# Two attention and mixture-of-experts layers on one core: four row scatters in flight, sixteen a round, and shared weights loaded in attention 1

### What is the reference?

```python
x = x + _L0_attn_ref(_layernorm(x), ...)
x = x + _L0_ffn_ref(_layernorm(x), ...)
x = x + _L1_attn_ref(_layernorm(x), ...)
x = x + _L1_ffn_ref(_layernorm(x), ...)

def _L1_ffn_ref(...):        # T = 2048 tokens in all, H = 256, E = 32, K = 8, I = 128, SI = 256
    scores = jax.nn.sigmoid(x @ router_w)
    # the top 4 of 8 groups of experts by their two best scores + bias, then the top K experts in them
    _, top_k_index = jax.lax.top_k(masked, K)
    tkw = take(scores, top_k_index); tkw = tkw / tkw.sum(-1, keepdims=True) * ROUTED_SCALE
    # each chosen expert: silu(x @ w_gate) * (x @ w_up) @ w_down, weighted by tkw and summed over the K
    shared = jax.nn.silu(x @ sw_gate) * (x @ sw_up) @ sw_down
    return routed + shared
```

### What does the change do?

There are now four semaphores for the scatters instead of two, so that in `finish` a scatter waits for the one four places earlier. In attention's rounds up to round 8 every step issues two scatters (before: two in even steps, one in odd ones); the later rounds still issue one a step. That makes 96 scatters in `attention` and 32 in `finish`. The shared expert's weights (0.79 MB) get their own buffer that lives through `attention` 1, are loaded at its start, and are no longer loaded in `finish`.

```diff
+IN_FLIGHT = 4
...
         @block.sync
         def _(sp):
             sp.wait_ge(env["late_loaded"], 16 * env["late_count"])
+            if front is not None:
+                sp.dma_start(front["ws"][:], front["w_shared"].rearrange("h p n -> p h n")).then_inc(shared_loaded, 16)
+                sp.wait_ge(shared_loaded, 16)
...
                     if front is not None and (i, j) >= (4, 4):
-                        for _ in range(2 if i <= B and j % 2 == 0 else 1):
+                        for _ in range(2 if i <= B else 1):
...
-        in_=front["rows"][:, t], in_offset=None).then_inc(front["scattered"][n % 2], 16)
+        in_=front["rows"][:, t], in_offset=None).then_inc(front["scattered"][n % IN_FLIGHT], 16)
...
-        ws = sb("ws", [P, 2, WCOLS])
...
-            sp.dma_start(ws[:], w_shared.rearrange("h p n -> p h n")).then_inc(shared_loaded, 16)
...
             for n in range(front["scattered_count"], K * NT):
-                wait(pool, front["scattered"][n % 2], 16 * (n // 2))
+                wait(pool, front["scattered"][n % IN_FLIGHT], 16 * (n // IN_FLIGHT))
                 scatter_rows(nc, front, layer, n)
-            for i in range(2):
-                pool.wait_ge(front["scattered"][i], 16 * K * NT // 2)
+            for landed in front["scattered"]:
+                pool.wait_ge(landed, 16 * K * NT // IN_FLIGHT)
...
-                if i == 0:
-                    pe.wait_ge(shared_loaded, 16)
...
-                     "scattered": [late.enter_context(nc.semaphore(f"scattered{i}")) for i in range(2)]}
+                     "scattered": [late.enter_context(nc.semaphore(f"scattered{i}")) for i in range(IN_FLIGHT)],
+                     "ws": sb("f_ws", [P, 2, WCOLS], F32, late), "w_shared": dram[1]["shared"]}
```

More of the change, by code:

```diff
@@ L411, in attention @@
         f_placed = sem("f_placed")
+        shared_loaded = sem("shared_loaded")
         bias_hi_done = sem("bias_hi_done")
@@ L1662, in finish @@
     ones_r = env["ones_r"]
-    const, xT, cum = moe["const"], front["xT"], front["cum"]
-    w_all, w_shared = dram["experts"], dram["shared"]
+    const, xT, cum, ws = moe["const"], front["xT"], front["cum"], front["ws"]
+    w_all = dram["experts"]
     E, K, NB = EXPERTS[layer], TOPK[layer], block_count(layer)
@@ L1701, in finish @@
         ps_r = pb("ps_r", [P, 512])
-        shared_loaded = sem("shared_loaded")
         wres_loaded = sem("wres_loaded")
```

### What does the profiler show before the change?

The page is one execution under the profiler, slowest core; times in us unless marked ns, Lnnn a source line. Parts: engine busy times, 40 slices in busy tenths (PEclk is TensorE's granted clock), DMA queues, the critical chain, the costliest instruction groups (busy, mean ns, idle before and its releaser), DMA issues. The chain is left out here.

```text
span 1224.2 us, 22115 instructions
## 1 busy us (share of the span) xinstructions
PE 904.8 (74%) x5927; PEld 705.0 (58%) x5927; DVE 697.1 (57%) x2692; ACT 461.6 (38%) x1164; POOL 625.1 (51%) x878
## 2 busy tenths in 40 slices
PE   0678888886886994378888897449149999999900
PEld 0456666654653883256666665325038888888800
DVE  4588888853642555466777665413015555555568
ACT  1336566642101441256655434101014444444400
POOL 2646665532163563337467668724726666656610
PEclk9769889987687997559888677569569999999955
DMA  9200000002323453100001112376335555555378
GB/s 301 103 2 1 1 2 2 2 2 108 125 95 111 142 157 105 51 1 2 2 28 61 61 71 83 118 289 266 123 118 175 175 181 178 167 171 178 105 286 332
DMA packets 72791, 136.99 MB, mean 112 GB/s; under 512 B 13102, under 2 KB 51421, under 8 KB 70624
## 3 DMA queue, kind: packets, MB, share of 16 engines
q1 hardware_dynamic: 51840, 85.15, 21.1%
q0 software_dynamic: 17632, 46.73, 10.8%
q10 hardware_dynamic: 3200, 3.70, 0.9%
HBM read 79.15 MB, written 62.39 MB: 116 GB/s over the span
## 5 line engine op out<-in xcount | busy, mean ns | idle before, releaser
L2019 POOL DMA_INDIRECT parts<-e_y,e_dest x206 | 202.6, 984 | 164.4 <-issue 120.0
L1914 PE MATMUL e_ps_u<-wres,e_xT 128*128 x824 | 214.1, 383 | 0.0
L961 DVE CUSTOM_DVE_ANT_0 a_masked<-a_ring,a_ahead 128x128 f32<-128x128 f32 (+1 forms) x512 | 152.1, 353 | 76.9 <-PE a_ring L551 75.8
L1249 POOL TENSOR_SCALAR_AFFINE_SELECT a_probs<-a_probs 128x256 f32<-128x256 f32 x256 | 108.6, 447 | 149.4 <-ACT a_probs L781 148.6
L1914 PEld LDWEIGHTS e_ps_u<-wres,e_xT 128*128 128x128 f32 x824 | 157.8, 192 | 21.9 <-issue 0.8
L1333 POOL DMA_INDIRECT rows<-f_rows,f_place_at x128 | 124.7, 974 | 70.2 <-DMA rows<-f_rows,f_place_at 42.6
L1984 DVE TENSOR_TENSOR e_hid<-e_act_out,e_ps_u 128x128 f32<-128x128 f32 x206 | 59.5, 289 | 145.2 <-PE e_ps_h L1922 83.4
L781 ACT ACTIVATE a_probs<-a_ring 128x768 f32<-128x768 f32 x128 | 104.7, 818 | 72.6 <-PE a_ring L575 71.4
L1955 ACT ACTIVATE e_act_out<-e_ps_u 128x128 f32<-128x128 f32 x206 | 57.1, 277 | 176.5 <-PE e_ps_u L1914 176.5
L1927 PE MATMUL e_ps_y<-wres,e_hT 128*128 x412 | 123.5, 382 | 0.1
L1906 PE MATMUL e_ps_x<-ident,e_xg 128*128 128x128 f32 x412 | 80.2, 277 | 52.5 <-DMA e_xg<-rows 52.5
(11 more groups left out here) (284 smaller groups left out, 2024.5 us busy)
## 6 DMA issues: line engine op xcount, KB each, us to landing
e_xg<-rows SPq DMA_DIRECT2D x159, 160.0 KB, 2.3
wres<-in_experts SPq DMA_DIRECT2D x4, 3072.0 KB, 26.4
f_rows<-parts SPq DMA_DIRECT2D x8, 1024.0 KB, 7.2
f_xT<-parts SPq DMA_DIRECT2D x8, 1024.0 KB, 8.1
e_xg<-rows SPq DMA_DIRECT2D x47, 144.0 KB, 2.2
wres<-in_experts SPq DMA_DIRECT2D x4, 1536.0 KB, 13.5
rows<-empty SPq DMA_DIRECT2D x1, 5120.0 KB, 24.1
e_yk<-parts SPq DMA_DIRECT2D x16, 256.0 KB, 2.7
```

What stands on the lines that cost most here:

```text
L961: last = nc.vector.tensor_tensor_reduce(out=masked[:, j % 2, hh, cols], in0=ring[:, hh, cols], in1=ahead[:, cols], scale=-1.0, scalar=BIG, ...
L1249: last = nc.gpsimd.affine_select(out=diagonal[:, :, a], in_=diagonal[:, :, a], compare_op=ALU.is_ge, fill=0.0, base=0, pattern=[[0, 2], [1 ...
L1914: last = nc.tensor.matmul(ps_u[b % 2][:, 0:2 * P], xT[b % 2][:, c * P:(c + 1) * P], wres[:, ds(e, 1), 2 * c * P:2 * (c + 1) * P].rearrange ...
L2019: nc.gpsimd.indirect_dma_start(out=parts[:, :], out_offset=bass.IndirectOffsetOnAxis(ap=dest[b % NY][:], axis=0), in_=y[b % NY][:], in_off ...
```

### How fast was the old version?

| | before |
|---|---|
| median of 3 runs, us | 1228.6 (1227.2 to 1234.05) |
| profiled execution, its own time, us | 1225.92 |
| its span in the profile, us | 1224.2 |
| mean granted TensorE clock | 0.817 of full speed |
| TensorE matmul busy, us | 904.8 (74%) |
| VectorE busy, us | 697.1 (57%) |
| ScalarE busy, us | 461.6 (38%) |
| GpSimd busy, us | 625.1 (51%) |
| scatters of layer 1's rows (L1333) | 128, 124.7 us busy, 974 ns each; 70.2 us idle before them, 42.6 us of it until an earlier scatter landed |

### What did the forecast say?

The prediction took GpSimd's scatters to end finish of layer 1, and GpSimd's slack to limit attention's cost. Net 32 - 7 = 25 us, so 1228.6 - 25 = about 1204 us, range 1194 to 1217.

### Did it help?

Change in run time: -2.9%.

The changed kernel takes 1195.2 us (median of 10 runs, 1187.7 to 1206.4) against 1230.9 us for the kernel before, run beside it (1222.6 to 1235.2). The ratio is 0.971, with a 95% interval of 0.968 to 0.975: 31 to 40 us faster. The profiled execution took 1198.0 us, its span is 1196.2 us.

What follows compares the result with a forecast made beforehand.

Steps and rivals of the forecast that it cites:

- What ends the stage: Finish of layer 1: GpSimd's last scatter lands at about 896.4 us, after TensorE and VectorE end the shared expert at 863.8.
- the case that the scatters end first: Finish: scatters end before the shared expert, which itself ends about 4.4 us earlier, near 860; stage 37 us shorter.
- The pace under the load: Finish, while expert weights load: 15 scatters in 41 us before; 17 remain after that, taking about 22 us.
- cautious bound: Finish: at the old rate under the load, all scatters would have landed by about 870; stage 26 us shorter.
- likelier case: Finish: four scatters in flight hide most waits, so they end before the shared expert, near 860.
- The price in attention: Attention 1: 18 more scatters, 23 us of GpSimd time, cost 7 us, at most 12; round 8 its full 5.
- the gain of the stage: Finish of layer 1 ends 26 to 37 us earlier, say 32.
- The way to a slower kernel: Attention: late masks stall TensorE every round, added scatters cost 46 us, finish gives back 32: 1243 us; chance of slower 0.04.

### Why was the prediction right?

The direction, the mechanism and the range (1194 to 1217 us) held; the likeliest time, 1204 us, was 9 us too high. The main cause of the 35.7 us that the kernel gained is that the stage behind attention 1 ended with GpSimd's queue of row scatters, 30 us after everything else in it, and that this queue was emptied: 18 scatters moved into attention's rounds, and the others were allowed four in flight. The stage fell from 99.9 to 57.3 us.

- **What ends the stage.** The prediction read from the timeline that the scatters, not the shared expert, came last, and it counted the 4.4 us by which the shared expert starts earlier only for the case that the scatters end first. Both were shown. With four in flight alone the kernel took 1214.7 us against 1231.05, with the 18 scatters moved alone 1211.4 us, with the shared expert's weights loaded early alone 1232.7 us, which is no change. With the first two parts and not the third the stage ended with the shared expert, and the early weights then took off another 5.7 us of it.
- **The pace under the load.** The prediction's cautious bound kept the old pace of one scatter in 2.7 us while the expert weights load (15 in 41 us); its likelier case let four in flight hide most of the waits. The likelier case came: 28 went out in the first 43 us with four in flight alone, 1.5 us apiece, and the waits for earlier scatters fell from 42.6 to 16.4 us there.
- **The price in attention.** Predicted 7 us for 23 us of added GpSimd time: 5 in round 8, where GpSimd has no slack, about half as much in round 7, and nothing in the earlier rounds, where it waited for the exponentials. Measured: 4.6 us between the first and the last scatter, and 1.5 us more up to the start of the next stage, 6.1 us. By the means of three profiles with 18 more scatters in attention and three without, round 8 became 4.9 us longer and round 7 2.5, as forecast, and between the first and the last scatter GpSimd's waiting for the exponentials fell from 21.4 to 1.9 us, so most of the added work went into the slack as read. But rounds 4 and 5, put at nothing, cost 3.7 us, and the 1.5 us up to the next stage were not in the sum. Round 6, put at nothing too, became 6.5 us shorter, at a granted clock of 0.74 against 0.50 to 0.66. That the total came out near 7 is therefore in part luck: without round 6 the rounds cost 11.1 us, near the upper end of 12 that the prediction allowed.
- **The term that was mis-sized** is the gain of the stage, 32 us forecast (26 to 37) against 42.6 measured. Three parts make the 10.6 us. The forecast took about the middle, 32, between scatters that still end late (26) and scatters that end first (37), and they ended first: 5 us. The shared expert ended 5.9 us earlier in the stage, not only the 4.4 us by which it started earlier: 1.5 us, in which TensorE did the same 133 matmuls in 47.6 instead of 49.0 us of busy time at a granted clock of 0.91 instead of 0.84. And the end of the stage before was taken at the landing of its last scatter, about 896.4 us, while the next stage's first gather came 6.1 us behind that landing; behind the shared expert's last sum it comes 2.0 us later: 4.1 us.

With the measured terms the sum is -42.6 + 4.6 + 1.5 = -36.5 us, against -35.7 by the medians. The way to a slower kernel that the prediction named, late masks that stall TensorE in every round, did not come: attention's stretch of scatters grew by 4.6 us, not 46.

What stays open: with all but the early weights the kernel measured 25.7 us below the kernel before, while its stages would make it 36.9 - 6.1 = 30.8. Executions of one kernel differ by more than that: two of the whole change took 1187.7 us at a mean granted clock of 0.834 and 1204.2 us at 0.814. So four runs do not resolve such a difference. Open is also whether the higher clock in round 6 belongs to the change; all three profiles with 18 more scatters there show it and none of the three without.

### What carries over to other kernels?

When a stage ends with one engine's queue, look for earlier stages in which that engine waits, and move work there: 18 scatters cost attention 4.6 us where they had held up the last scatter of the stage behind it by 26 us (91.2 to 65.2 us after its start, with nothing else changed). Look round by round, since such a small sum can hide longer rounds and one that the clock made shorter. Count the waits between an operation and its forerunners separately from the work: 42.6 us of waiting for landings went down to 16.4 us by two more semaphores alone. And price a part by what comes last once the other parts are in: the early weights were worth nothing alone, and 5.7 us of the stage with the rest.

### What did the runs show of the hardware?

The time from the last scatter of a stage to the next stage was longer where the stage had issued more scatters. After attention it was 8.40, 8.40 and 8.42 us with 78 scatters, and 9.89, 9.87 and 9.87 us with 96; after `finish`, the stage behind it, where the landing is waited for as well, 8.64, 8.63 and 8.69 us with 50, and 7.16 us with 32 where they still came last (one profile). Both differences, 1.47 and about 1.5 us for 18 scatters, make 0.08 us for each. Where the shared expert came last the same step took 2.0 us. What GpSimd does in this time the profile does not show, and it was not tried; nor was another cause than the number of scatters ruled out. By these 7.16 us the last scatter of the whole change, at 865.19 us, would have let the next stage start at 872.4 us (an estimate), 1.5 us before the shared expert did: the two ends of the stage now lie close together.

A scatter of 160 KB lands 2.5 us after its issue where nothing else loads the queues, and GpSimd issues one each 1.27 us. The Trainium skill (DMA: Bandwidth & Descriptors, Anatomy of one DMA — SWDGE (gpsimd) path) gives 2.0 us plus the bytes at 436 GB/s for a DMA of this path, an estimate of 2.4 us for 163,840 bytes; the trace agrees.
